# A graph attention kernel whose TensorE signals come from DRAIN instructions

### What does this kernel compute?

```python
for r in range(R):
    mask = edge_types == r
    q = jnp.einsum('eh,khd->ekd', x_dst, W_Q[r])
    k = jnp.einsum('eh,khd->ekd', x_src, W_K[r])
    v = jnp.einsum('eh,khd->ekd', x_src, W_V[r])
    logits = (q * k).sum(-1) / scale + attn_bias[r][None, :]
    masked_logits = jnp.where(mask[:, None], logits, NEG)
    max_v = jnp.maximum(jax.ops.segment_max(masked_logits, dst, num_segments=n), NEG)
    exp_l = jnp.where(mask[:, None], jnp.exp(masked_logits - max_v[dst]), 0.0)
    attn = exp_l / (jax.ops.segment_sum(exp_l, dst, num_segments=n)[dst] + 1e-12)
    out = out + jax.ops.segment_sum(attn[:, :, None] * v, dst, num_segments=n)
out = out.reshape(n, HIDDEN) @ out_proj_w.T + out_proj_b
h = out + node_embeddings
# layer norm of h with gamma and beta, then x + that, and a layer norm again
```

### Which lines change?

In the steps, the semaphore increment that the last product of a piece of work carried now stands on a `drain()` of TensorE behind it. This holds for the expanded queries, the turned logits, the weights turned back, the projections, the query pieces, and the last group of sums in each step. The other groups of sums in a step and everything in the tail keep the increment on the product.

```diff
-            def queries(m):
+            def queries(m, drained=True):
...
-                last.then_inc(q_expanded, 1)
+                (e.drain() if drained else last).then_inc(q_expanded, 1)
-            def turn(i, n):
+            def turn(i, n, drained=True):
...
-                last.then_inc(turned, 1)
+                (e.drain() if drained else last).then_inc(turned, 1)
-            def back(n):
+            def back(n, drained=True):
...
-                last.then_inc(attn, 1)
+                (e.drain() if drained else last).then_inc(attn, 1)
-            def collect(f):
+            def collect(f, drained=False):
...
-                last.then_inc(collected, 1)
+                (e.drain() if drained else last).then_inc(collected, 1)
-            def project(o):
+            def project(o, drained=True):
                 b = plan.order[o]
-                e.matmul(project_at(o), aggT[:, b * 128:(b + 1) * 128], woT[:, :], start=True,
-                         stop=True).then_inc(projected, 1)
+                last = e.matmul(project_at(o), aggT[:, b * 128:(b + 1) * 128], woT[:, :], start=True, stop=True)
+                (e.drain() if drained else last).then_inc(projected, 1)
...
                     e.matmul(P, xqT[:, n % 2, :], wq[:, r0:r1, :].rearrange("p r c -> p (r c)"), start=True,
-                             stop=True).then_inc(qsum, 1)
+                             stop=True)
                 else:
                     e.matmul(parts(P), negb[:, :], stc[:, r0:r1, part - 1, :], start=False, stop=True,
-                             skip_group_check=True).then_inc(qsum, 1)
+                             skip_group_check=True)
+                e.drain().then_inc(qsum, 1)
...
                 for f in range(collected_until(s - 1), collected_until(s)):
-                    collect(f)
+                    collect(f, f == collected_until(s) - 1)
...
-            queries(194)
-            turn(64, 128)
-            queries(195)
+            queries(194, False)
+            turn(64, 128, False)
+            queries(195, False)
```

More of the change, by code:

```diff
@@ L1869, in tensor_fast @@
             collect(183)
-            back(62)
+            back(62, False)
             collect(184)
             collect(185)
-            turn(65, 128)
-            turn(66, 16)
+            turn(65, 128, False)
+            turn(66, 16, False)
             e.wait_ge(added, 183)
             collect(186)
-            back(63)
+            back(63, False)
             collect(187)
@@ L1885, in tensor_fast @@
             e.wait_ge(full_sum, TOTAL[63])
-            project(19)
+            project(19, False)
             e.wait_ge(added, 192)
             e.wait_ge(below, SHIFT[LASTW])
[L1889 to L1893, removed]
+            project(20, False)
+            project(21, False)
+            back(64, False)
+            back(65, False)
+            back(66, False)
             collect(192)
@@ L1899, in tensor_fast @@
             e.wait_ge(resid, 20)
-            project(22)
-            project(23)
+            project(22, False)
+            project(23, False)
             collect(196)
@@ L1905, in tensor_fast @@
             e.wait_ge(resid, 22)
-            project(24)
+            project(24, False)
         def tensor(e):
```

### What did one profiled run look like?

One profiled execution on the slowest core, in us unless ns is written; L12 is line 12 of the kernel. 1 busy time (PEld: TensorE's weight loads), 2 busy tenths in 40 slices (PEclk: granted clock), 3 DMA queues, 4 the chain that ended last, 5 costly groups with the idle time before them and its releaser, 6 DMA issues.

```text
span 1124.3 us, 18831 instructions
## 1 busy us (share of the span) xinstructions
PE 864.4 (77%) x5180; PEld 771.8 (69%) x5180; DVE 1000.2 (89%) x1855; ACT 535.6 (48%) x979; POOL 770.0 (68%) x856
## 2 busy tenths in 40 slices
PE   9944587797877968767776887778778868888686
PEld 4523487686777857766676876767678757877586
DVE  2665888999989998999899999998999999999996
ACT  5634544455445545544554544544544444444412
POOL 0057777777777777777777777777777777777720
PEclk9966655556556565656566665566655555555555
DMA  8986666667666566655666566766665656665500
GB/s 326 376 287 195 188 211 204 173 182 206 181 191 190 175 195 188 196 171 168 194 199 181 170 185 190 203 172 177 193 187 176 178 162 194 172 167 167 152 11 14
DMA packets 121375, 209.25 MB, mean 186 GB/s; under 512 B 22845, under 2 KB 79546, under 8 KB 121166
## 3 DMA queue, kind: packets, MB, share of 16 engines
q0 software_dynamic: 37632, 102.81, 32.1%
q1 hardware_dynamic: 82626, 102.94, 29.7%
q10 hardware_dynamic: 1008, 2.25, 0.6%
HBM read 176.92 MB, written 30.99 MB: 185 GB/s over the span
## 4 chain that ended last, share of the span: by engine, by line
DVE 39%; issue 25%; PE 20%; DMA 7%; POOL 5%; DVEq 2%; ACT 1%; SPq 0%; ACTq 0%; POOLq 0%
PE pp L1813 6%; DVE LW L1278 5%; DMA ring<-KVtab,kvi 5%; DVE pool L1340 5%; DVE av L647 5%; POOL ring L1653 5%; DVE pool L1369 5%; PE pp L1761 4%; DVE pool L1244 3%; PE pp L555 3%; DVE pool L1266 3%; PE pp L1798 3%; DVE Tt L1256 3%; DVE Yt L1326 2%; DVE ohn L631 2%
## 5 line engine op out<-in xcount | busy, mean ns | idle before, releaser
L1653 POOL DMA_INDIRECT ring<-KVtab,kvi x784 | 757.9, 967 | 302.5 <-issue 229.1
L1761 PE MATMUL pp<-qwin,pool 128*128 128x128 bf16 x2352 | 262.2, 293 | 99.1 <-issue 58.3
L1761 PEld LDWEIGHTS pp<-qwin,pool 128*128 128x128 bf16 x2352 | 240.6, 142 | 129.3 <-issue 118.4
L1813 PE MATMUL pp<-ohn,av 128*128 128x32 f32 x1464 | 300.0, 373 | 2.9 <-DVE av L647 2.8
L1813 PEld LDWEIGHTS pp<-ohn,av 128*128 128x128 f32 x1464 | 296.6, 305 | 4.0 <-DVE av L647 3.8
L867 ACT ACTIVATE pool<-rkb,npid 128x512 bf16<-128x512 bf16 x196 | 139.7, 713 | 107.0 <-DMA rkb<-Ktab 99.9
L1798 PEld LDWEIGHTS pp<-sel,pool 120*128 120x128 f32 (+1 forms) x536 | 130.3, 325 | 65.3 <-issue 64.1
L1798 PE MATMUL pp<-sel,pool 120*128 120x24 f32 (+1 forms) x536 | 129.7, 390 | 50.7 <-DVE av L647 45.9
L1266 DVE TENSOR_TENSOR pool<-pp,ring 128x512 f32<-128x512 f32 x196 | 133.1, 679 | 37.1 <-DMA ring<-KVtab,kvi 21.1
L871 ACT ACTIVATE pool<-pool,one 128x512 bf16<-128x512 bf16 x196 | 141.4, 722 | 6.3
L1278 DVE TENSOR_REDUCE LW<-pool 128x32 f32<-128x512 f32 x196 | 132.7, 677 | 0.2
(11 more groups left out here) (130 smaller groups left out, 846.5 us busy)
## 6 DMA issues: line engine op xcount, KB each, us to landing
rkb<-Ktab SPq DMA_DIRECT2D x196, 128.0 KB, 4.2
mk<-Mtab SPq DMA_DIRECT2D x201, 100.2 KB
qwin<-Qfast SPq DMA_DIRECT2D x196, 96.0 KB
KVtab<-pool SPq DMA_DIRECT2D x25, 640.0 KB, 5.9
ring<-KVtab,kvi POOLq DMA_INDIRECT x784
Qfast<-pool SPq DMA_DIRECT2D x21, 480.0 KB, 3.3
Qfast<-ring SPq DMA_DIRECT2D x4, 480.0 KB, 7.0
xs<-in_x_b SPq DMA_DIRECT2D x5, 320.0 KB, 4.8
```

The source lines that it names most:

```text
L1653: e.indirect_dma_start(kv[:, home(m), j, :], None, KV, bass.IndirectOffsetOnAxis(kvi[:, 4 * q + j:4 * q + j + 1], 0)).then_inc(kv_in[m % 6 ...
L1761: last = e.matmul(pp[2 + m % 2][:, j * C:(j + 1) * C], ohr[:, m % OR, j * C:(j + 1) * C], qwin[:, m % 2, k * C:(k + 1) * C], start=(k == 0 ...
L1813: last = e.matmul(sums_at(f), weighed_at(f)[:, j, :], hot_at(f)[:, j, :], start=(j == 0), stop=(j == 3))
```

### How long did it take before?

| | before |
|---|---|
| time, median of 3 runs | 1126.53 us (1125.19 to 1127.88) |
| the profiled execution's own time | 1125.98 us |
| its span | 1124.3 us |
| PE busy | 864.4 us (77%) |
| DVE busy | 1000.2 us (89%) |
| ACT busy | 535.6 us (48%) |
| POOL busy | 770.0 us (68%) |
| mean granted TensorE clock | 0.593 |

### What did the forecast say?

The prediction took GpSimd's gathers to pace the steps, VectorE close behind. Growing 18 waits for queries by 0.3 us each gave 1126.5 + 5 = 1131.5 us; it predicted 1131 us, between 1119 and 1148 us.

### Did it help?

The edit cost 8.9% of the run time.

| | before | after |
|---|---|---|
| time, median | 1126.01 us (1123.96 to 1128.16, 8 runs) | 1226.64 us (1224.01 to 1232.32, 8 runs) |
| ratio | | 1.0895, 95% interval 1.0874 to 1.0916 |
| span of the profiled execution | 1124.3 us | 1223.4 us |
| PE busy | 864.4 us | 1020.2 us |
| PE idle (span less busy) | 260 us | 203 us |

What follows compares the result with a forecast made beforehand.

Steps and rivals of the forecast that it cites:

- Nothing shows the signal to come late, so an earlier one has little to win: TensorE's signals in the steps: earlier ones could win back at most 7 us, plus a little of VectorE's idle time.
- A DRAIN exposes the next weight load and the filling of the array, 0.10 to 0.15 us, 65 to 95 us in all: TensorE behind each drain: lost overlap exposes load and filling, 0.10 to 0.15 us each, about 0.4 us per 5 us step.
- There are about 640 of them: Drain count: 194 queries, 64 turns, 62 weights, some 175 groups of sums, 19 projections, 126 query cuts.
- Slack of about 1 us a step covers most; only the 18 waits for queries grow, by 0.3 us each, so 5 us: TensorE's slack in the steps hides most drain cost; GpSimd's 18 waits for queries grow, giving 1126.5 + 5 us.
- The clock was left out: TensorE's clock in the steps: the prediction has no term for it and gives no size.

### Why the prediction missed

**Main cause.** The DRAINs make TensorE the engine that the steps wait for. Each of the 586 holds it for about 0.39 us, by this estimate 229 us in all, and with the cut stream its granted clock fell from 0.593 to 0.539. TensorE had 260 us of idle time before. This covers the first part, and the rest goes to the end: 1126.01 us became 1226.64 us. With every signal put back on its product and only bare DRAINs behind, the kernel still took 1223.55 us.

An account from the two pages. Busy time of TensorE rose by 156 us; 586 x 0.16 = 94 us of it is the uncovered end of the last product, which leaves 62 us for products at a slower clock. With 586 x 0.23 = 135 us of idle time at the DRAINs, TensorE needs 94 + 62 + 135 = 291 us more. Its other idle time shrank from 260 us to 203 - 135 = 68 us, so 192 us were absorbed, and 99 us are left: the 99.1 us by which the span grew. The sum closes by construction; the split, from the spacing at one place, is an estimate. Two other readings of the traces bound the clock's share. Gap by gap, the idle time at the DRAINs (each gap counted up to 0.235 us) is 123 us and not 135, which leaves 50 us for the clock. And TensorE was busy at the upper clock level for 162 us before and for 76 us after; the 86 us of work that moved to the lower level take at most 1.9 times as long there (1.28 against 0.67 us for twelve query products, but 1.86 against 1.68 us for the weights turned back), so at most 78 us more. So the clock's share on TensorE is some 50 to 80 us.

**The prediction, point by point.**

- *Nothing shows the signal to come late, so an earlier one has little to win.* This held: the bare DRAINs took as long as the signalling ones.
- *A DRAIN exposes the next weight load and the filling of the array, 0.10 to 0.15 us, 65 to 95 us in all.* This is the term from which the miss starts. That overlap is lost was right, but the price was too small by a factor of about three (0.39 us, some 229 us in all), and its parts were others: I priced it by the length of one weight load, of which the trace shows only 0.03 us ahead of the product. The rest is 0.16 us for the last product's end, which nothing covers now, and 0.20 us from that end to the start of the next load. What TensorE does in these 0.20 us no run shows; a second DRAIN adds 0.07 us of idle time and 0.08 us of the kernel's time, so most of it is not the length of the instruction.
- *There are about 640 of them.* There are 586; the last groups of sums were 121 and not 175, as 72 of the 193 steps collect nothing. This error went the other way and is small.
- *Slack of about 1 us a step covers most; only the 18 waits for queries grow, by 0.3 us each, so 5 us.* This is the step that failed, by that price. At 586/193 = 3.04 DRAINs a step and 0.39 us each the stall is 1.18 us a step, and the slack was about 1.1 us (before, TensorE was idle for 89 us in 400 to 600 and 800 to 1000 us together, at 5.09 us a step). The excess alone would be only some 10 us; the rest of the 100 us comes with the slower clock and with idle time that the stalls did not use up (68 us of other idle time are left by the account above). The number of waits is not fixed: GpSimd's waits for queries went from 18 with 7.0 us to 82 with 115.8 us. DRAINs behind the queries alone, 0.39 us a step, cost only 10.8 us, and there the waits for queries did stay at 18 and grew by 0.36 us each: within the slack the reasoning was sound, and with a price of 0.12 us for each of the 3.04 it would have stayed there.
- *The clock was left out.* It was put at nothing without a reason. The mean granted clock fell from 0.593 to 0.539, in the steps to 0.51. What this is worth shows in the timeline of before, the engine PE alone, where the lower of the two levels (1.2 GHz) gives way to the upper one (2.4 GHz) in a run of products with no gap:

```profile
559.20 1.06 PE L1776 MATMUL LT<-ident,LM 128*120 128x128 f32 x4
560.05 0.63 PE L1834 MATMUL pp<-pool,negb 128*128 128x512 bf16 x1
560.48 1.84 PE L1798 MATMUL pp<-sel,pool 120*128 120x24 f32 x8
562.16 0.83 PE L1761 MATMUL pp<-qwin,pool 128*128 128x128 bf16 x12
562.83 1.92 PE L1813 MATMUL pp<-ohn,av 128*128 128x32 f32 x16
564.59 0.47 PE L1831 MATMUL pp<-wq,xqT 128*128 128x128 f32 x2
...
567.08 0.83 PE L1761 MATMUL pp<-qwin,pool 128*128 128x128 bf16 x12 [0.43 <-DVE pool L1266]
```

  and in the windows view of before, TensorE alone (busy, granted clock, DMA):

```profile
560.00:562.00 2.00, 2.00 (x11) 0.60 0.48 140
562.00:564.00 2.00, 2.00 (x25) 1.00 0.41 128
```

  Sixteen records of sums at 605.14, at the lower level, last 3.27 us to the start of the next piece, at the upper level 1.76 us (562.83 to 564.59); twelve queries 1.28 against 0.67 us. A run without a gap is not always enough: from 602 to 610 us TensorE was busy all the time before the change, and the granted clock stayed at 0.50. After the change the same work reads like this, a gap ahead of nearly each piece and no piece at the upper level:

```profile
558.54 2.04 PE L1832 MATMUL pp<-wq,xqT 128*128 128x512 f32 x2 [0.23 <-issue]
560.81 2.03 PE L1799 MATMUL pp<-sel,pool 120*128 120x24 f32 x8 [0.23 <-issue]
563.08 1.44 PE L1762 MATMUL pp<-qwin,pool 128*128 128x128 bf16 x12 [0.23 <-issue]
564.74 0.76 PE L1820 MATMUL pp<-woT,aggT 128*128 128x128 f32 x2 [0.23 <-issue]
565.73 3.59 PE L1814 MATMUL pp<-ohn,av 128*128 128x32 f32 x16 [0.23 <-issue]
```

  The Trainium skill ("TensorE: Matmul & The Clock Gate", section "HAM oscillation — how this bites in real kernels") tells of a kernel in which waits for DMA between groups of products send the clock back to the lower level each time. The trace agrees in that idle time between the pieces and the lower level come together: here it is 0.23 us behind most DRAINs, and the granted clock is 0.51 in the steps.

That DRAINs lower the clock was shown by two kernels. With repeated products in place of the DRAINs, some 217 us of work at the lower level, the clock rose to 0.684 and the kernel took 1151.04 us. With the DRAINs added to that kernel the clock was 0.574 and the time 1412.53 us (one run), 261 us more, against an estimated 229 us of stalls. How the 100 us of the change itself divide between stall and clock is not shown: no run kept the clock up with the DRAINs in place. The account above gives 62 of 291 us on TensorE to the clock, with 50 to 80 us by the other readings; all are estimates.

**Why the loss is not proportional.** DRAINs behind the queries alone (194) cost 11 us, the other 392 alone cost 35 us, all 586 together cost 100 us. GpSimd's waits for the queries go the same way: 7.0 us before, then 13.5, 43.7 and 115.8 us. The likely reading, argued and not tested by itself: as long as TensorE has idle time in a step, a stall mostly shortens a wait for VectorE or ScalarE, and past that point it goes into the loop in which GpSimd's gathers wait for the queries and VectorE waits for both. The granted clock fell along with it (0.593, 0.587, 0.561, 0.539), so a part of the bend may be the clock's.

### What carries over to other kernels?

A DRAIN between short pieces of products costs not its own length but the overlap around it: here 0.39 us, five times its own 0.07 to 0.08 us. Price it from the spacing of two pieces at one clock level, multiply by the number in a step, and hold that against the idle time of TensorE in the step and not against the waits that are seen now; where the product comes near the slack, the count of waits is no guide any more. And a small gap often repeated can cost twice, by itself and by the clock, while added products may be cheap: here 217 us of them cost 27 us, as at least 96 us came back by the clock and as much again fell into idle time.

### What did the runs show of the hardware?

- A DRAIN held TensorE for 0.39 us behind twelve bf16 products at the lower clock level (1.67 us against 1.28 us to the next piece), and for 0.41 us behind eight records of fp32 products (2.27 us from 560.81 us on after, 1.86 us from 601.50 us on before); a second one right behind added 0.08 us of time (one run).
- Behind a DRAIN, the next weight load began 0.20 us after the last product's modelled end, and its product 0.03 us after the load's start (medians over the trace after, in all six kinds of work).
- The increment on a product and the one on a DRAIN gave the same time within the intervals (ratios 1.0892 and 1.0895 to before).
- Some 217 us more work without DRAINs, counted at the lower level, raised the granted clock from 0.593 to 0.684 and cost 27 us; 586 DRAINs lowered it again to 0.574 (one run).
